# A two-layer gated cross-attention network on one core: rotation tables made inside the iterations of attention 0, and a new order of work with an f16 bias in attention 1

## The chip, the cores and the metric

The kernel runs on one core of a Trainium2 chip. The metric is device time in microseconds (us) of one execution; less is better. The engines are TensorE (PE, with its weight loads shown apart as PEld), VectorE (DVE), ScalarE (ACT), GpSimd (POOL) and SyncE (SP), which here only issues transfers. Each engine runs its own list of instructions in order and waits on semaphores that the others raise.

## The reference

4096 tokens of width 256 (64 sequences of 64) pass two layers, each of a cross-attention to a context of the same size and of a mixture of experts. Each is added to x behind a layer norm and times a tanh gate:

```python
x = x + tanh(g_xattn[0]) * attention0(layernorm(x), ctx)   # 16 heads of 128, 4 key heads, rms norm, rotation by position, no mask
x = x + tanh(g_ffn[0])   * experts0(layernorm(x))          # top 2 of 8, silu
x = x + tanh(g_xattn[1]) * attention1(layernorm(x), ctx)   # 16 heads of 16, mask, biases, its delta is layer-normed again
x = x + tanh(g_ffn[1])   * experts1(layernorm(x))          # top 2 of 12, capped
```

Attention 0 rotates queries and keys: `x * cos(emb) + rotate_half(x) * sin(emb)`, with emb = position times 64 frequencies. Queries and keys have positions of their own. Attention 1 ends in `delta = ctx @ Wo.T + bo` and a layer norm of delta.

## The kernel before

**Tiles and stages.** A tile is 128 tokens (two sequences), so there are 32 tiles. The program runs attention 0 over all tiles, then the experts of layer 0, attention 1 over all tiles (from 1402 us to 1694 in the profile), and the experts of layer 1. Each stage has one function, and in it one instruction list per engine. Matmuls that need more than f16 are done as three f16 products: high by high, high by low, low by high.

**Attention 0** (function attention0). Every engine runs iteration(t, p, c): projections, rotation and squares of tile t, softmax and weighing of tile p = t - 1, output projection and residual of tile c = t - 2. iteration(1, 0, None) is written out, then a loop runs over c from 0 to 29, then two more iterations are written out. PE's order in an iteration begins with the output projection of c, with x_turn(t), the transposes of the normed x, in it, and goes on with the projections k0, k1, q2, then scores and weighing of p, the projections q0, q3, q1, v1 (function project, L540), transposes, and v0. The projections share three PSUM banks (proj0 to proj2): k0, q0 and v1 all use proj2, and project waits until DVE and ACT have read the use before. Of the other engines' work in an iteration these matter here:

- DVE: statistics (L768 to L772) and standard_x (L778, writes xn) of t; normalize(p, w) (reciprocal L832, then E), rotate, low_out(p, w) (L843, the low halves of the output of p, which PE's output projection reads), sum_squares (L812).
- ACT: exponentials(p, w) (L1014), turned_P(p, w) (L1022), squares of the projections (L979 for keys, L985 for queries), turned_out (L1028). Its order in an iteration is: context, exponentials 0, high_x, exponentials 1, turned_P 0, squares k0, turned_P 1, turned_y, squares k1 and q2, turned_out 0, exponentials 2 and 3, squares q0 and q3, and so on.

**The rotation tables** (class RopeTables, L57 to L121). There are 64 columns of angles, two per tile (the positions of the queries and of the keys), each 64 frequencies wide. They are made in five parts, with edges at columns 0, 4, 20, 36, 52, 64, so part 0 serves tiles 0 and 1, part 1 tiles 2 to 9, and part 4, 12 columns wide, the last tiles. For a part, DVE reduces the angles in seven steps (reduce: L96 position times frequency; L98 and L99 rounding; L101 three times, which takes off the multiples of 2 pi; L102 the clamp), ACT makes the tables (sines: L112 Abs, L113 Sin, L115 Sin of the cosine), and SP stores them to DRAM (store), from where each tile's slice is loaded. One buffer holds angle, turns and table, so the parts follow each other. Parts 2 to 4 stand between the work of tile 0 and iteration(1, 0, None) on DVE (from L939), ACT (from L1111) and SP (L377). On DVE:

```python
            for k in range(2, len(rope.parts)):
                rope.reduce(dve, k)
            dve.wait_ge(ac_const, 2)
            iteration(1, 0, None)
```

and on ACT, where moved_rq(0) (L1006, writes rqT) stands just before:

```python
            for k in range(2, len(rope.parts)):
                rope.sines(act, k)
            act.wait_ge(const_in, 16 * 9)
            act.activation(tgate[:, :], gate[:, 0:1], ACT.Tanh).then_inc(ac_const, 1)
            act.wait_ge(ac_const, 1)
...
            act.activation(tgate[:, :], tgate[:, :], ACT.Copy, scale=1.0 / WSCALE).then_inc(ac_const, 1)
            iteration(1, 0, None)
```

The Tanh is L1114, the Copy behind it L1117; DVE waits for both.

**Attention 1** (function attention1). One helper, walk, gives every engine a pipeline of ten lags: iteration(g) works on tiles g[0] = n, g[1] = n - 1 and so on. Ten iterations are written out, a loop runs over 22 tiles, and nine more are written out. In an iteration the order on PE is: turn_y, turn_context (L1831), query_key (L1758), route (L1852), result (L1836 the bias, L1838 the output projection), weigh 0 (L1822), turn_x (L1774), weigh 1, value (L1758, 64-row halves of a bank), scores (L1809). The bias bo enters as a matmul of one row of ones with the f32 row bo, which opens the sum of result. The norm of the tile (xn) is made by DVE in standard_x from the mean and the root that POOL made in root_x (L1687 onward); the second norm (yn) is made by ACT in standard_y, for which POOL also makes a shift (function move, L1693).

Of the kernel before, what the change touches and what calls it, by code (L numbers as in the profile page):

```python
# [7 lines left out]
F16 = mybir.dt.float16  # L8
# [5 lines left out]
P = 128  # L14
# [33 lines left out]
class RopeTables:  # L48
# [33 lines left out]
    def reduce(self, dve, k):  # L82

        def chain(instruction):
            self.steps += 1
            instruction.then_inc(self.step, 1)
            dve.wait_ge(self.step, self.steps)
# [5 lines left out]
        if k:  # L93

            dve.wait_ge(self.made, 3 * k)
        chain(dve.tensor_tensor(y, self.pos_f[:, part, :].broadcast_to(shape), self.freq[:, :, :].broadcast_to(shape),  # L96
                                ALU.mult))
        chain(dve.tensor_scalar(r, y, 1.0 / TWO_PI, ROUND, ALU.mult, ALU.add))  # L98
        chain(dve.tensor_scalar(r, r, -ROUND, None, ALU.add))  # L99
        for pi in (PI_A, PI_B, PI_C):  # L100
            chain(dve.scalar_tensor_tensor(out=y, in0=r, scalar=-pi, in1=y, op0=ALU.mult, op1=ALU.add))  # L101
        dve.tensor_scalar(y, y, -3.1415925, 3.1415925, ALU.max, ALU.min).then_inc(self.reduced, 1)  # L102
# [75 lines left out]
def attention0(nc, NT, a, rope_dram, context_dram, wq, wk, wv, wo, weights, later, constants, const_done, ident, X, y1, logits):  # L178
# [21 lines left out]
    with ExitStack() as ctx:  # L200
# [105 lines left out]
        K, QK, QKV, ALL = 1, 5, 6, 10  # L306
        kv_out = sem("kv_out")
# [3 lines left out]
        def _(sp):  # L311
# [65 lines left out]
            for k in range(2, len(rope.parts)):  # L377
                rope.store(sp, k)
            load(2)
            sp.wait_ge(rope.stored, 16 * len(rope.parts))  # L380
            with sp.Fori(0, NT - 3) as c:
# [380 lines left out]
        def _(dve):  # L762
# [109 lines left out]
            def iteration(t, p, c):  # L872
# [66 lines left out]
            for k in range(2, len(rope.parts)):  # L939
# [10 lines left out]
        def _(act):  # L950
# [86 lines left out]
            def iteration(t, p, c):  # L1037
# [73 lines left out]
            for k in range(2, len(rope.parts)):  # L1111
                rope.sines(act, k)
# [1373 lines left out]
```

## Time and profile before

| | |
|---|---|
| median of 3 runs | 1812.05 us (1810.89 to 1814.98) |
| the profiled execution's own time | 1812.1 us |
| its span on the core | 1810.3 us, 46671 instructions |
| mean granted TensorE clock | 0.969 of full speed |
| busy: PE | 1690.6 us, 93% |
| busy: PEld | 1249.0 us, 69% |
| busy: DVE | 1245.4 us, 69% |
| busy: ACT | 1080.8 us, 60% |
| busy: POOL | 894.7 us, 49% |

The profile cuts the span into 40 slices of 45 us and gives the busy share of each in tenths, 9 for 90% and more:

```profile
PE   3199999999999999999997999999998799999799
DVE  6577777877778777787775824444444577877666
ACT  4476777767777677776775553333332466667343
PEclk8599999999999999999999999999999799999899
```

Slices 1 to 22 are attention 0, then come the experts of layer 0, attention 1 in slices 32 to 38, and the experts of layer 1. Busy shares are means over stages with different limits, so a stage is read by its own stretch.

### The profile page before, as it was taken

The numbers are of one execution on the slowest core, as the hardware profiler recorded it, in microseconds if no ns is written. First come the engines' busy times: TensorE is split into PE (matmuls) and PEld (weight loads), VectorE is DVE, ScalarE is ACT, GpSimd is POOL, SyncE is SP. The second block draws the span as 40 slices with busy tenths as digits, with TensorE's granted clock in tenths as the row PEclk, the third lists the DMA queues.
The fourth block names the chain that finished last, engine by engine and source line by source line (L and its number), as shares of the span: only waits on it lengthen the run. The fifth ranks groups of instructions, "written<-read, shape, count | busy, mean of one in ns | idle before, by whom it ended". The sixth has DMA issues, their size and how long they took to land. (4 is left out here: it accounts for less than half of the span.)

```text
span 1810.3 us, 46671 instructions
## 1 busy us (share of the span) xinstructions
PE 1690.6 (93%) x13736; PEld 1249.0 (69%) x13736; DVE 1245.4 (69%) x2674; ACT 1080.8 (60%) x3186; POOL 894.7 (49%) x1270
## 2 busy tenths in 40 slices
PE   3199999999999999999997999999998799999799
PEld 1177777777777777777776546666665688888477
DVE  6577777877778777787775824444444577877666
ACT  4476777767777677776775553333332466667343
POOL 4166767767677676776762012222220566665100
PEclk8599999999999999999999999999999799999899
DMA  5110110101101011010120631111111211111011
GB/s 184 67 31 20 38 31 25 38 19 38 33 24 38 19 38 33 23 38 19 38 63 10 209 116 58 59 59 59 59 59 42 60 45 52 43 48 34 1 33 62
DMA packets 108570, 88.85 MB, mean 49 GB/s; under 512 B 48113, under 2 KB 98930, under 8 KB 108498
## 3 DMA queue, kind: packets, MB, share of 16 engines
q1 hardware_dynamic: 102018, 70.14, 13.1%
q0 software_dynamic: 6480, 17.70, 3.6%
q8 instruction: 51, 0.84, 0.2%
q14 instruction: 21, 0.17, 0.0%
HBM read 61.70 MB, written 26.08 MB: 48 GB/s over the span
## 5 line engine op out<-in xcount | busy, mean ns | idle before, releaser
L1014 ACT ACTIVATE score<-score,nb,rqT 128x128 f32<-128x128 f32 x512 | 224.0, 449 | 1.3 <-DVE nb L826 1.3
L1388 POOL DMA_INDIRECT e_rows<-y,index x67 | 63.3, 944 | 256.8 <-PE e_turn_x L1416 256.8
L439 POOL TENSOR_TENSOR q<-q 128x512 f32<-128x512 f32 x128 | 159.1, 1274 | 21.0 <-DVE q L804 20.9
L843 DVE TENSOR_TENSOR attnT_lo<-outp,attnT_hi 128x512 f16<-128x512 f32 x128 | 87.7, 685 | 105.3 <-ACT attnT_hi L1028 105.3
L1492 ACT ACTIVATE e_iThi<-e_turn_i 128x512 f16<-128x512 f32 x71 | 42.4, 597 | 170.0 <-PE e_turn_i L1424 170.0
L655 PE MATMUL outp<-wo_hi,attnT_hi 128*128 128x256 f16 x512 | 140.6, 275 | 1.4 <-DVE attnT_lo L843 1.4
L655 PE MATMUL outp<-wo_lo,attnT_hi 128*128 128x256 f16 x512 | 140.3, 274 | 0.0
L655 PE MATMUL outp<-wo_hi,attnT_lo 128*128 128x256 f16 x512 | 140.2, 274 | 0.0
L622 PE MATMUL score<-kT,qT 128*128 128x128 f32 x1024 | 135.8, 276 | 0.0
L645 PE MATMUL outp<-PT,v 128*128 128x256 f32 x512 | 131.9, 380 | 3.8 <-DVE attnT_lo L843 3.8
L622 PEld LDWEIGHTS score<-kT,qT 128*128 128x128 f32 x1024 | 127.6, 193 | 1.7
L1014 ACT ACTIVATION_READ_ACCUMULATOR score<-score,nb,rqT 128x1 f32 x512 | 115.0, 225 | 0.0
L979 ACT ACTIVATE proj<-proj 128x128 f32<-128x128 f32 x256 | 69.2, 271 | 76.4 <-DVE k L804 72.7
L1432 PE MATMUL e_up<-e_w_hi,e_xThi 128*128 x284 | 108.2, 381 | 1.1 <-DVE e_xTlo L1511 1.1
L1432 PE MATMUL e_up<-e_w_lo,e_xThi 128*128 x284 | 108.3, 381 | 0.0
L1432 PE MATMUL e_up<-e_w_hi,e_xTlo 128*128 x284 | 108.1, 381 | 0.0
L465 POOL TENSOR_TENSOR rq<-rq,half_neg 128x8 f32<-128x8 f32 x64 | 105.0, 1641 | 5.0
L540 PE MATMUL proj<-wq_hi,kv_hi 128*128 128x512 f16 x256 | 98.3, 384 | 9.4 <-DVE wq_lo L169 6.9
L439 POOL TENSOR_TENSOR k<-k 128x512 f32<-128x512 f32 x64 | 84.3, 1317 | 42.2 <-DVE k L804 42.2
L1703 POOL DMA_INDIRECT a_rows<-sorted,a_now x64 | 63.7, 995 | 79.4 <-DVE X L1897 68.8
L645 PEld LDWEIGHTS outp<-PT,v 128*128 128x128 f32 x512 | 89.8, 191 | 15.3 <-ACT PT L1022 2.9
L540 PE MATMUL proj<-wq_hi,kv_lo 128*128 128x512 f16 x256 | 98.2, 384 | 0.0
(328 smaller groups left out, 5396.3 us busy)
## 6 DMA issues: line engine op xcount, KB each, us to landing
sorted<-e_result SPq DMA_DIRECT2D x71, 128.0 KB, 1.7
split_b_stage<-in_e_w SPq DMA_DIRECT2D x16, 512.0 KB, 4.4
raw<-rope_tables SPq DMA_DIRECT2D x192, 32.0 KB, 2.0
xt<-in_x SPq DMA_DIRECT2D x32, 128.0 KB, 2.3
ctx<-in_ctxT SPq DMA_DIRECT2D x32, 128.0 KB, 2.2
xres<-in_x SPq DMA_DIRECT2D x32, 128.0 KB, 2.1
y<-yn SPq DMA_DIRECT2D x32, 128.0 KB, 1.7
split_b_stage<-in_e_wo SPq DMA_DIRECT2D x8, 512.0 KB, 3.8
```

Of the source, the lines that this page charges most:

```text
L439: pool.tensor_tensor(y, y, z, ALU.add).then_inc(po_add, 1)
L465: pool.tensor_tensor(rq[:, part], rq[:, part], half_neg[:, part], ALU.pow).then_inc(po_r, 1)
L540: i = pe.matmul(out, left(c, a), right(c, b), start=(n == 0), stop=(n == len(steps) - 1))
L622: i = pe.matmul(score[w % 2][:, m * P:(m + 1) * P], qT[:, b, h:h + 2, :], kT[:, b, h // GROUP, :], start=True, stop=True)
L645: i = pe.matmul(outp[:, k * 256:(k + 1) * 256], v[:, b, g * HD0:(g + 1) * HD0], PT[:, w % 2, 2 * k:2 * k + 2, :], start=True, stop=True)
L655: i = pe.matmul(outp[:, 0:D], attnT[a][:, h, :, :], wo[b][:, h * D:(h + 1) * D], start=(h == 0 and a == b), stop=(h == H0 - 1 and a == 1))
L843: dve.tensor_tensor(attnT[1][:, part, w // 2, :], outp[:, :].rearrange("p (h s) -> p h s", h=2 * GROUP), attnT[0][:, part, w // 2, :], ALU ...
L979: i = act.activation(y, y, ACT.Square, accum_out=ssk[:, n * KV0 + h:n * KV0 + h + 1])
L1014: i = act.activation(part, part, ACT.Exp, bias=nb[:, w % 2, m:m + 1], scale=rqT[:, w // 2, pair:pair + 1], accum_out=es[:, w % 2, m:m + 1])
L1388: pool.indirect_dma_start(rows[:, t % SLOTS, :], None, y1, bass.IndirectOffsetOnAxis(ap=index[:, t:t + 1], axis=0)).then_inc(rows_in[t % S ...
L1432: i = pe.matmul(bank[:, 0:width], left[a][:, k, c * P:(c + 1) * P], right[b][:, bass.ds(e * (chunks * width) + c * width, width)], start=( ...
L1703: pool.indirect_dma_start(rows[:, k, :], None, sorted0, bass.IndirectOffsetOnAxis(ap=now[:, k:k + 1], axis=0)).then_inc(rows_in[k], 16)
```

## The change

Two things are changed. In **attention 0** parts 2 to 4 of the rotation tables no longer stand ahead of iteration(1, 0, None). The first nine turns of the loop are written out (TABLED = 9), and three turns make one part. In the first of three, DVE does steps 0 to 3 of the seven; in the second, steps 4 to 6; in the third, ACT makes the sines, behind turned_P(p, 0). SP stores the part in the turn after. In **attention 1** the order of work is new on PE, DVE, ACT and POOL, with other lags: ACT, not DVE, standardises x (POOL makes a shift for it too), and the bias is f16. It is held as 64 rows: rows 0 to 31 hold bo in f16, rows 32 to 63 the rest of bo times 2048, and the matrix of the other side has ones in row 0, 1/2048 in row 32 and zeros elsewhere. Three more DVE instructions make it.

RopeTables.reduce becomes seven calls of reduce_step(dve, k, step), each of which waits for the step before. DVE in attention 0:

```diff
+            def iteration(t, p, c, part=None, first=0):
...
+                def table(k):
+                    if part is not None and first + k < rope.STEPS:
+                        rope.reduce_step(dve, part, first + k)
...
                     maximum(p, 1)
+                    table(0)
                     normalize(p, 0)
...
                 if p is not None:
+                    table(1)
                     low_out(p, 2)
                 if t is not None:
                     sum_squares(t, 0)
                 if p is not None:
+                    table(2)
+                    table(3)
                     low_out(p, 3)
...
-            for k in range(2, len(rope.parts)):
-                rope.reduce(dve, k)
             dve.wait_ge(ac_const, 2)
             iteration(1, 0, None)
-            with dve.Fori(0, NT - 2) as c:
+            for c in range(TABLED):
+                part = c // EVERY + 2
+                iteration(c + 2, c + 1, c, part if c % EVERY < 2 and part < len(rope.parts) else None, 4 * (c % EVERY))
+            with dve.Fori(TABLED, NT - 2) as c:
                 iteration(c + 2, c + 1, c)
```

ACT in attention 0, whose loop is cut in the same way (a part where c % EVERY is 2):

```diff
                     exponentials(p, 1)
                     turned_P(p, 0)
+                if part is not None:
+                    rope.sines(act, part)
```

Attention 1: the bias, and standard_x, which leaves DVE for ACT:

```diff
-        row1 = sb("row1", [1, P])
+        row1 = sb("row1", [2 * LOW_AT, P], F16)
+        bo = sb("bo_parts", [2 * LOW_AT, D], F16)
...
-                pe.matmul(fin[:, D:2 * D], row1[:, :], k1.bo[:, :], start=True, stop=False)
+                pe.matmul(fin[:, D:2 * D], row1[:, :], bo[:, :], start=True, stop=False)
...
-                dve.tensor_scalar(xn[:, :], row(t), mv[:, 0, 0:1], rstd[:, 0:1], ALU.subtract,
-                                  ALU.mult).then_inc(v_sx, 1)
...
+                act.activation(xn[:, :], row(t), ACT.Identity, bias=shift[:, 0:1], scale=rstd[:, 0:1]).then_inc(a_sx, 1)
```

The order on PE in attention 1 is now: weigh 0, route, weigh 1, turn_x, value, scores, turn_context, turn_y, query_key, result. ACT's begins with standard_y, keep_value, standard_x, turned_context, high_y.

**ACT in attention 0.** The instructions of the written-out iteration before, from the second exponentials (score to es) through turned_P (PT), the squares of k0 (proj), turned_out (attnT_hi) and the exponentials 2 and 3 to the squares of q0 and q3 (sq):

```order
L1014 ACTIVATE score,es<-score,nb,rqT 128x128 x4
L1022 ACTIVATE PT<-turnB 128x512
L979 ACTIVATE proj,ssk<-proj 128x128 x4
L1022 ACTIVATE PT<-turnB 128x512
L979 ACTIVATE proj,ssk<-proj 128x128 x4
L985 ACTIVATE sq<-proj 128x512
L1028 ACTIVATE attnT_hi<-outp 128x8x64
L1014 ACTIVATE score,es<-score,nb,rqT 128x128 x8
L985 ACTIVATE sq<-proj 128x512 x2
```

and the same place in the changed kernel, in a turn with sines:

```order
L1057 ACTIVATE PT<-turnB 128x512
L125 ACTIVATE turns<-angle 128x1024
L126 ACT_TABLE_LOAD
L126 ACTIVATE table<-angle 128x16x64
L128 ACTIVATE table<-turns,half_pi 128x16x64
L1014 ACTIVATE proj,ssk<-proj 128x128 x4
L1057 ACTIVATE PT<-turnB 128x512
L1070 ACTIVATE ynT<-turnA 128x256
L1014 ACTIVATE proj,ssk<-proj 128x128 x4
L1020 ACTIVATE sq<-proj 128x512
L1063 ACTIVATE attnT_hi<-outp 128x8x64
L1049 ACT_TABLE_LOAD
```

Behind the first PT stand the three activations of a part with a load of tables before the first Sin, and a second load stands before the next exponentials. This comes three times, in the turns c = 2, 5 and 8.

**DVE in attention 0.** The end of an iteration before, from normalize(p, 3) (E) through sum_squares (ssq) to low_out (attnT_lo):

```order
L836 TENSOR_TENSOR E<-score,er 128x512
L812 TENSOR_REDUCE ssq<-sq 128x8
L843 TENSOR_TENSOR attnT_lo<-outp,attnT_hi 128x8x64
L812 TENSOR_REDUCE ssq<-sq 128x8
L843 TENSOR_TENSOR attnT_lo<-outp,attnT_hi 128x8x64
```

and in the changed kernel, in a turn with steps 0 to 3 (step 0 stands earlier, before normalize(p, 0)):

```order
L860 TENSOR_TENSOR E<-score,er 128x512
L836 TENSOR_REDUCE ssq<-sq 128x8
L101 TENSOR_SCALAR turns<-angle 128x1024
L867 TENSOR_TENSOR attnT_lo<-outp,attnT_hi 128x8x64
L836 TENSOR_REDUCE ssq<-sq 128x8
L103 TENSOR_SCALAR turns<-turns 128x1024
L106 SCALAR_TENSOR_TENSOR angle<-turns,angle 128x1024
L867 TENSOR_TENSOR attnT_lo<-outp,attnT_hi 128x8x64
```

One step now stands before low_out(p, 2) and two before low_out(p, 3).

**PE in attention 1.** The loop before, from the bias (a_bo) and output projection of result through weigh 0 (a_outp), turn_x (a_turn from a_xn) and weigh 1 to value (a_proj):

```order
L1836 MATMUL a_fin<-a_bo,a_row 128x256
L1838 MATMUL a_fin<-a_wo,a_cxT 128x256 x2
L1814 ISA
L1822 MATMUL a_outp<-a_vz,a_E 64x34 x8
L1772 REGISTER_ALU
L1774 MATMUL a_turn<-ident,a_xn 128x128 x2
L1814 REGISTER_ALU
L1822 MATMUL a_outp<-a_vz,a_E 64x34 x8
L1758 MATMUL a_proj<-a_wv_hi,a_cT 64x128
```

and in the changed kernel, from the same bias on:

```order
L1888 MATMUL a_fin<-a_bo_parts,a_row 128x256
L1890 MATMUL a_fin<-a_wo,a_cxT 128x256 x2
L1874 MATMUL a_outp<-a_vz,a_E 64x34 x8
L1904 MATMUL a_turn<-gate_hi,yThi 128x12
L1904 MATMUL a_turn<-gate_lo,yThi 128x12
L1904 MATMUL a_turn<-gate_hi,yTlo 128x12
L1904 MATMUL a_turn<-gate_hi,yThi 128x12
L1904 MATMUL a_turn<-gate_lo,yThi 128x12
L1904 MATMUL a_turn<-gate_hi,yTlo 128x12
L1874 MATMUL a_outp<-a_vz,a_E 64x34 x8
L1826 MATMUL a_turn<-ident,a_xn 128x128 x2
L1810 MATMUL a_proj<-a_wv_hi,a_cT 64x128
```

Between the two weighs now stands route (the six products of 12 columns) in the place of turn_x, and turn_x stands between weigh 1 and value, which followed each other directly before. The bias reads the f16 array bo_parts.

## Rows read from the trace of the kernel before

In the busy time by stretches (rows 1) the columns are the stretch in us from the span's start, its length, busy us and number of instructions (x) of PE, then the same of PEld, DVE, ACT and POOL, the mean granted clock, the DMA engines' busy share, and GB/s. In the orders of time (rows 2 to 9) they are start in us, duration in us, engine, line and operation, out<-in with the shape, the instructions in the row (x), and in brackets the idle time before it with its releaser. In the groups (rows 10) they are the count, busy us, mean ns of one, then the idle us before and what ended most of it.

**Rows 1.** busy time by stretches, in the loops of attention 0 and 1.

```profile
400.00:700.00 300.00, 300.00 (x2114) 227.29 (x2113) 234.89 (x462) 222.84 (x777) 214.96 (x287) 1.00 0.12 31
...
1500.00:1550.00 50.00, 50.00 (x785) 41.96 (x784) 39.65 (x115) 33.45 (x91) 32.20 (x60) 1.00 0.16 47
```

**Rows 2.** PE in order of time, the first transposes of tile 1.

```profile
88.19 0.66 PE L532 MATMUL turnA<-ident,xn 128*128 128x128 f32 x2 [36.86 <-DVE xn L778]
```

**Rows 3.** DVE in order of time, from the angles of part 2 to tile 1.

```profile
55.37 1.22 DVE L96 TENSOR_TENSOR angle<-pos_f,freq 128x1024 f32<-128x1024 f32 x1
...
58.08 3.74 DVE L101 SCALAR_TENSOR_TENSOR angle<-turns,angle 128x1024 f32<-128x1024 f32 x3
...
85.98 0.43 DVE L770 BATCH_NORM_STATS2 stats<-xt 128x6 f32<-128x256 f32 x1 [4.32 <-ACT tgate L1117]
```

**Rows 4.** ACT in order of time, the same stretch.

```profile
53.90 0.18 ACT L1006 ACTIVATE rqT<-turnA 128x16 f32<-128x16 f32 x1
...
62.58 1.06 ACT L112 ACTIVATE turns<-angle 128x1024 f32<-128x1024 f32 x1 [8.50 <-DVE angle L102]
...
64.49 1.13 ACT L115 ACTIVATE table<-turns,half_pi 128x1024 f32<-128x1024 f32 x1
...
84.12 1.28 ACT L1114 ACT_TABLE_LOAD   x1
```

**Rows 5.** DVE in order of time, an iteration of attention 0's loop.

```profile
308.04 0.69 DVE L843 TENSOR_TENSOR attnT_lo<-outp,attnT_hi 128x512 f16<-128x512 f32 x1 [1.52 <-ACT attnT_hi L1028]
...
311.60 0.69 DVE L843 TENSOR_TENSOR attnT_lo<-outp,attnT_hi 128x512 f16<-128x512 f32 x1 [1.74 <-ACT attnT_hi L1028]
...
316.38 0.18 DVE L832 RECIPROCAL er<-es 128x4 f32<-128x4 f32 x1 [0.83 <-ACT score L1014]
```

**Rows 6.** PE in order of time, the same loop.

```profile
312.91 0.28 PE L655 MATMUL outp<-wo_hi,attnT_hi 128*128 128x256 f16 x1
...
313.03 0.27 PE L655 MATMUL outp<-wo_lo,attnT_hi 128*128 128x256 f16 x1
...
331.55 0.38 PE L540 MATMUL proj<-wv_hi,kv_hi 128*128 128x512 f16 x1
```

**Rows 7.** ACT in order of time, the same loop.

```profile
319.29 0.61 ACT L1022 ACTIVATE PT<-turnB 128x512 f32<-128x512 f32 x1
...
322.21 0.26 ACT L979 ACTIVATE proj<-proj 128x128 f32<-128x128 f32 x1 [2.31 <-DVE k L804]
...
329.74 1.13 ACT L985 ACTIVATE sq<-proj 128x512 f32<-128x512 f32 x2
```

**Rows 8.** PE in order of time, an iteration of attention 1's loop.

```profile
1520.56 0.38 PE L1831 MATMUL a_fin<-ident,a_cx 128*128 128x128 f32 x2
...
1520.78 0.22 PE L1758 MATMUL a_proj<-a_xThi,a_wq_hi 128*128 128x128 f16 x1
...
1522.75 0.69 PE L1836 MATMUL a_fin<-a_bo,a_row 1*128 1x256 f32 x2
...
1523.38 1.13 PE L1838 MATMUL a_fin<-a_wo,a_cxT 128*128 128x256 f32 x4
...
1524.44 1.12 PE L1822 MATMUL a_outp<-a_vz,a_E 128*64 128x34 f32 x16
...
1525.49 0.44 PE L1774 MATMUL a_turn<-ident,a_xn 128*128 128x128 f32 x2
...
1525.86 0.94 PE L1822 MATMUL a_outp<-a_vz,a_E 128*64 128x34 f32 x13
...
1527.58 1.12 PE L1809 MATMUL a_score<-a_qT,a_kz 32*128 32x64 f32 x32
```

**Rows 9.** PE in order of time, attention 1, its second tile.

```profile
1429.34 0.22 PE L1758 MATMUL a_proj<-a_wv_hi,a_cT 128*64 128x128 f16 x1
...
1430.25 0.34 PE L1809 MATMUL a_score<-a_qT,a_kz 32*128 32x64 f32 x4
```

**Rows 10.** costliest groups of instructions, POOL's shift in attention 1.

```profile
L1693 POOL TENSOR_SCALAR a_shift<-a_mv,a_rstd 128x1 f32<-128x1 f32 x32 | 12.2, 381 | 6.6 <-POOL a_rstd L1687 6.6
```

More of the change, by code:

```diff
@@ L80, in prepare, with reduce_step @@
         self.steps = 2
[L82 to L87, printed above, removed]
+    STEPS = 7
+    def reduce_step(self, dve, k, step):
         part = self.parts[k]
@@ L92, in reduce @@
         y, r = self.angle[:, 0:n, :], self.turns[:, 0:n, :]
[L93 to L102, printed above, removed]
+        if step == 0:
+            if k:
+                dve.wait_ge(self.made, 3 * k)
+            i = dve.tensor_tensor(y, self.pos_f[:, part, :].broadcast_to(shape), self.freq[:, :, :].broadcast_to(shape),
+                                  ALU.mult)
+        else:
+            dve.wait_ge(self.step, self.steps)
+        if step == 1:
+            i = dve.tensor_scalar(r, y, 1.0 / TWO_PI, ROUND, ALU.mult, ALU.add)
+        if step == 2:
+            i = dve.tensor_scalar(r, r, -ROUND, None, ALU.add)
+        if 3 <= step <= 5:
+            pi = (PI_A, PI_B, PI_C)[step - 3]
+            i = dve.scalar_tensor_tensor(out=y, in0=r, scalar=-pi, in1=y, op0=ALU.mult, op1=ALU.add)
+        if step == 6:
+            dve.tensor_scalar(y, y, -3.1415925, 3.1415925, ALU.max, ALU.min).then_inc(self.reduced, 1)
+        else:
+            i.then_inc(self.step, 1)
+            self.steps += 1
+    def reduce(self, dve, k):
+        for step in range(self.STEPS):
+            self.reduce_step(dve, k, step)
     def sines(self, act, k):
@@ L376, in _ @@
             load(1)
-            for k in range(2, len(rope.parts)):
-                rope.store(sp, k)
+            sp.wait_ge(rope.stored, 32)
             load(2)
+            for c in range(TABLED + 1):
+                store(c)
+                load_res(c + 1)
+                load(c + 3)
+                part = c // EVERY + 1
+                if c and c % EVERY == 0 and part < len(rope.parts):
+                    rope.store(sp, part)
+                if c % 8 == 6 and c // 8 + 3 <= len(rope.parts):
+                    sp.wait_ge(rope.stored, 16 * (c // 8 + 3))
             sp.wait_ge(rope.stored, 16 * len(rope.parts))
-            with sp.Fori(0, NT - 3) as c:
+            with sp.Fori(TABLED + 1, NT - 3) as c:
                 store(c)
@@ L1118, in _ @@
             iteration(1, 0, None)
-            with act.Fori(0, NT - 2) as c:
+            for c in range(TABLED):
+                part = c // EVERY + 2
+                iteration(c + 2, c + 1, c, part if c % EVERY == 2 and part < len(rope.parts) else None)
+            with act.Fori(TABLED, NT - 2) as c:
                 iteration(c + 2, c + 1, c)
@@ L1708, in root_x @@
                 pool.wait_ge(v_stx, last(2, t, 2))
-                power(0, p_rx, t, 2)
+                if not (isinstance(t, int) and t == 0):
+                    pool.wait_ge(a_sx, last(1, t - 1, 1))
+                power(0, p_rx, t, 3)
+                move(0, p_rx, t)
             def root_d(t):
@@ L1875, in iteration @@
                     scores(g[4])
+                if g[5] is not None:
+                    turn_context(g[5])
+                if g[8] is not None:
+                    turn_y(g[8], (v_xlo, g[3]), (v_log, g[9]), (v_ylo, g[9]))
+                if g[3] is not None:
+                    query_key(g[3], (odd + 3) % 2)
+                if g[5] is not None:
+                    result(g[5])
             walk(pe, iteration)
@@ L1905, in mean_x @@
             def mean_x(t):
+                if not (isinstance(t, int) and t == 0):
+                    dve.wait_ge(p_rx, last(3, t - 1, 3))
                 dve.wait_ge(v_stx, last(2, t, 1))
@@ L1908, in mean_x @@
                 dve.bn_aggr(mv[:, 0, :], stats[:, 0, :]).then_inc(v_stx, 1)
-            def standard_x(t):
-                dve.wait_ge(p_rx, last(2, t, 2))
-                if not (isinstance(t, int) and t == 0):
-                    dve.wait_ge(e_x, last(1, t - 1, 1))
-                dve.tensor_scalar(xn[:, :], row(t), mv[:, 0, 0:1], rstd[:, 0:1], ALU.subtract,
-                                  ALU.mult).then_inc(v_sx, 1)
             def low_x(t):
@@ L2048, in _, with standard_x @@
             act.wait_ge(v_const, 10)
-            act.wait_ge(p_const, 6)
+            act.wait_ge(p_const, 8)
+            def standard_x(t):
+                act.wait_ge(p_rx, last(3, t, 3))
+                if not (isinstance(t, int) and t == 0):
+                    act.wait_ge(e_x, last(1, t - 1, 1))
+                act.activation(xn[:, :], row(t), ACT.Identity, bias=shift[:, 0:1], scale=rstd[:, 0:1]).then_inc(a_sx, 1)
             def standard_y(t):
```

132 lines of the change are left out of this document (66 added, 66 removed).

## The prediction

> **What bounds the kernel now.** I read the busy time by stretches first. In the loop of attention 0, TensorE (PE) is busy for 300.00 of 300 us, in that of attention 1 for 50.00 of 50, while VectorE (DVE), ScalarE (ACT) and POOL have room [rows 1]. So in both loops time is won only by less work on PE, and lost wherever PE is made to wait; nothing later gives such a wait back. Then PE's order of time around the start: there is one large hole, 36.86 us before the x_turn of tile 1, released by DVE's xn [rows 2]. DVE's own order shows why: from 55.37 us it reduces the angles of parts 2, 3 and 4, then stands 4.32 us for ACT's tgate before the statistics of tile 1 at 85.98 [rows 3]. ACT makes the sines of these parts, then loads the tables for Tanh at 84.12 [rows 4]. The hole is the angle work of parts 2 to 4, done by DVE and ACT in turns, with PE waiting.
>
> **The change, attention 0: the hole.** All of parts 2 to 4 leaves the start. ACT reaches Tanh right behind rqT, which ends at 53.90 + 0.18 = 54.08 [rows 4]. From the table load to the statistics it was 85.98 - 84.12 = 1.86 us [rows 3, 4], so the statistics now start at 54.08 + 1.86 = 55.94. DVE is free at 55.37, where its reduction began, so ACT ends this wait. What was at 85.98 is at 55.94: **-30.0 us**. The x, the context and the tables of tile 1 were asked for before this place in SP's list, and the tables that tiles 2 to 9 need are part 1, made long before, so no transfer takes the hole's place.
>
> **The change, attention 0: DVE's share of the moved work.** A part's seven steps are spread over two iterations. In the first of three, one step of 1.22 stands before normalize(p, 0), one of 0.7 before low_out(p, 2), and one of 0.7 with one of 3.74 / 3 = 1.25 before low_out(p, 3) [rows 3]. (The 0.7 is the last step, between the end of the 3.74 and ACT's start at 62.58 [rows 3, 4].) At these three places DVE waits 0.83, 1.52 and 1.74 us for ACT today [rows 5]. So normalize(p, 0) is 0.4 late, low_out(p, 2) not at all, low_out(p, 3) 0.2 to 0.3. The latter then ends at about 312.6 instead of 312.29 [rows 5], and PE asks for it at 312.91 [rows 6]. The second iteration inserts 1.25, 1.25 and 0.7 at the same places and fits as well. The lateness of 0.4 meets a waiting DVE further down. **0 us**, bounds 0 and 6 x 0.4 = 2.4.
>
> **The change, attention 0: ACT's share.** This one I do not find hidden. In every third iteration the sines stand behind turned_P(p, 0), which ends at 319.29 + 0.61 = 319.90; the squares of k0 start at 322.21, after 2.31 idle [rows 7]. The three activations of a part take from 62.58 to 64.49 + 1.13 = 65.62, that is 3.04 [rows 4]. The order of instructions shows a table load before the first Sin and another before the next Exp; one takes 1.28 [rows 4]. So the squares of k0 start at 319.90 + 3.04 + 1.28 = 324.22, 2.0 late. ACT has no wait between there and the squares of q0, and the Exp's load comes in between, so these start at 329.74 + 2.0 + 1.28 = 333.0 [rows 7], and the first of the two is done 0.6 later, at 333.6. PE wants that bank (proj2) for project v1 at 331.55 [rows 6] and must wait until ACT has squared q0 in it: 2.1 us of stall. Parts 2 and 3 cost 2.1 each; part 4 is 12 tables wide instead of 16, its sines 0.76 shorter, and costs 1.3. **+5.5 us**. Bounds: 0, if ACT catches up in waits I read too tightly, and 13, if each load costs twice its row. The Trainium skill (ScalarE: Activation LUTs, What ACT_TABLE_LOAD costs) states about 1283 ns for the load and about 1380 ns of drain besides, 2.66 us for a switch, and asks to batch by table set, which speaks against this change. The load's row agrees, and the drain is seen in none of my rows; by the page's price the six switches would add 8.3 us more and the sum below would be 1791.5.
>
> **The change, attention 1: the bias.** In the loop the two passes of the f32 bias hold PE from 1522.75 to 1523.38, 0.63 us [rows 8]. In f16 it is one pass of 256 columns; the f16 matmuls of that width start 0.12 apart in attention 0 [rows 6]. So 0.51 is saved per tile. That the weights are 64 rows instead of 1 changes no column count.
>
> **The change, attention 1: the order on PE.** Two things are lost. The matmuls of value write 64-row halves of a bank and begin before the last ones of weigh(1) are through: the two together last 1527.58 - 1525.86 = 1.72 us, where a weigh alone takes 1525.49 - 1524.44 = 1.05 [rows 8] and a value alone 1430.25 - 1429.34 = 0.91 [rows 9]. So today 0.24 overlaps, and turn_x now stands between them: +0.24. And route now stands between the two weighs. turn_x in that place takes 0.37 against 0.22 for the same pair of transposes in turn_context [rows 8]; so two changes of shape cost 0 to 0.15, and I take 0.10. The Trainium skill (TensorEngine Tiling (Array Packing), Key Properties) says that a change of tiling mode drains TensorE; the 0.37 agrees, and by that rule alone the whole 0.15 would be due, 1.6 us more over 32 tiles. Per tile: -0.51 + 0.24 + 0.10 = -0.17, times 32: **-5.4 us**, bounds -0.51 x 32 = -16.3 and 0.
>
> **The change, attention 1: the other engines.** standard_x moves from DVE to ACT, and POOL gains a shift, 0.38 plus 0.21 of waiting [rows 10]. The first tile's way to PE is longer by that 0.6, by ACT's slower instruction and by three more constants on DVE: **+1.0 us** once, bounds 0 and 2. In the loop I charge nothing: PE stays the bound [rows 1], and with standard_x ahead of turned_context on ACT, the context is still due on PE only after query_key.
>
> **The sum**, against the profiled execution's own 1812.1 us (span 1810.3), which is also the median of the runs, 1812.05: 1812.1 - 30.0 + 0 + 5.5 - 5.4 + 1.0 = **1783.2 us**.
>
> **The rivals.** First, PE's shapes cost nothing and the whole bias is won: 1812.1 - 30.0 + 5.5 - 16.3 + 1.0 = 1772.3. For it: PE is the bound in that loop. Against it: the 1.72 and the 0.37 of [rows 8]. Second, a change of tables costs ACT twice its row: each of the three iterations loses 2.56 more, 1783.2 + 7.7 = 1790.9. For it: the only load in these rows stands at the start, where ACT has little else to do, so what one costs amid an iteration is not shown. Against it: nothing in [rows 4] shows more than 1.28. Third, the one that ends slower: attention 0's iterations have no room at all, and every inserted instruction lengthens them. DVE's part is 62.58 - 55.37 = 7.2 us [rows 3, 4], in 2.75 parts 19.8; ACT's is 3.04 x 2.75 = 8.4 and 6 x 1.28 = 7.7; together 35.9 instead of the 5.5: 1783.2 + 30.4 = 1813.6, just slower, and measurably so if handing over costs more than 2 us besides. It decides from 34.4 us of cost on. Against it stand the waits of 0.83, 1.52, 1.74 and 2.31 us that the insertions meet [rows 5, 7]. That the change does not do what it says is excluded for the hole, since the instructions are seen to leave the start.
>
> **How the numbers follow.** My forecast gets 0.68, its own range 1778 to 1789; the first rival 0.13, the second 0.14, the third 0.03, and 0.02 is for what I do not see. The range that should hold the time 8 times in 10 runs from 1773 (little short of the first rival) to 1793 (past the second). A measurement of this kernel tells from no change what differs by about 0.2%, 3.6 us. Forecast and first two rivals are faster by far more, 0.95; from the third about half is within 0.2%, half slower. With the unseen split over the three: faster 0.96, same 0.02, slower 0.02.
>
> **What would show it.** The hole on PE before tile 1's x_turn shrinks from 36.86 to about 6.8 us. In the iterations with sines PE waits about 2 us at project v1 for ACT; two loads of 1.28 stand on ACT in each; elsewhere in attention 0 PE stays without a hole. In attention 1 the bias takes about 0.12 and a tile of the loop some 0.2 less than now, with no idle time on PE. I am wrong if PE's waits in those three iterations are near 0 or above 4 us, if the hole stays above 10 us because another wait takes its end, or if PE stands idle in attention 1's loop waiting for ACT.

## The result and the profile after

The changed kernel takes **1783.67 us** (median of 4 runs: 1783.48, 1776.70, 1784.66, 1783.86), the kernel before 1811.47 in the same comparison; the ratio is 0.9835, 95% interval 0.9806 to 0.9863. Forecast were 1783.2 us and a range of 1773 to 1793. The profiled execution took 1783.48 us, its span is 1781.7, 28.6 less than before. The total is right almost to the half microsecond, but only some of its terms are: two errors of 6 us cancel.

Four lines of the page after (span and busy times, and PE and the granted clock in 40 slices):

```profile
span 1781.7 us, 45868 instructions
PE 1683.6 (94%) x13704; PEld 1248.5 (70%) x13704; DVE 1242.4 (70%) x2645; ACT 1107.3 (62%) x3224; POOL 915.5 (51%) x1304
...
PE   3899999999999999999996999999998699999799
...
PEclk8899999999999999999998999999999599999899
```

The hole is gone from slice 2 of PE. The clock is new: the 32nd slice, where attention 1 begins, has a 5 (7 before). PE in order of time, at four places of attention 0:

```profile
58.04 0.66 PE L556 MATMUL turnA<-ident,xn 128*128 128x128 f32 x2 [6.84 <-DVE xn L802]
...
113.48 0.41 PE L631 MATMUL turnA<-rq,ident 128*64 128x8 f32 x8 [0.65 <-POOL rq L489]
...
157.05 0.38 PE L564 MATMUL proj<-wq_hi,kv_hi 128*128 128x512 f16 x1 [0.43 <-ACT sq L1020]
...
162.96 0.38 PE L564 MATMUL proj<-wv_hi,kv_hi 128*128 128x512 f16 x1 [1.50 <-ACT sq L1020]
```

The first answers to [rows 2]: 36.86 us have become 6.84, and what DVE waits for there is ACT's tgate, as forecast (DVE in order of time):

```profile
55.83 0.43 DVE L794 BATCH_NORM_STATS2 stats<-xt 128x6 f32<-128x256 f32 x1 [0.51 <-ACT tgate L1152]
```

Of PE's four rows the last two stand in the turn c = 2, with sines; the last is project v1, as forecast, and a shorter wait for the squares of q2 goes before it. The second, in the turn c = 0 with DVE's steps 0 to 3, was not forecast: PE waits for POOL.

A ledger from the starts of the same transposes in both traces (x_turn in attention 0, turn_x in attention 1; after minus before):

| up to | after - before, us | change in the stretch (minus is time won) |
|---|---|---|
| x_turn of tile 1 | -30.15 | -30.15 (the hole) |
| x_turn of tile 31 | -22.31 | +7.84: turns with sines 2.26 + 2.25 + 1.62, turns with steps 0 to 3 0.72 + 0.88 + 0.32, the rest -0.2 |
| end of attention 0 | -23.84 | -1.53 |
| first turn_x of attention 1 | -22.31 | +1.53 |
| turn_x of its fourth tile | -16.72 | +5.59 |
| turn_x of its last tile | -27.44 | -10.72 |
| end of attention 1 | -28.87 | -1.43 |

### ACT: the table loads, to the hundredth

ACT in order of time, turn c = 2:

```profile
148.45 0.61 ACT L1057 ACTIVATE PT<-turnB 128x512 f32<-128x512 f32 x1
148.92 1.08 ACT L125 ACTIVATE turns<-angle 128x1024 f32<-128x1024 f32 x1
150.02 1.28 ACT L126 ACT_TABLE_LOAD   x1
151.31 1.06 ACT L126 ACTIVATE table<-angle 128x1024 f32<-128x1024 f32 x1
152.28 1.13 ACT L128 ACTIVATE table<-turns,half_pi 128x1024 f32<-128x1024 f32 x1
153.32 0.25 ACT L1014 ACTIVATE proj<-proj 128x128 f32<-128x128 f32 x1
...
157.40 1.28 ACT L1049 ACT_TABLE_LOAD   x1
158.70 0.43 ACT L1049 ACTIVATE score<-score,nb,rqT 128x128 f32<-128x128 f32 x1
```

A load takes 1.28, as in [rows 4], and stands within 0.02 us of its neighbours on both sides. The squares of k0 come 1.96 late in the iteration (2.0 forecast), those of q0 3.3 late. The Trainium skill (ScalarE: Activation LUTs, What ACT_TABLE_LOAD costs) adds some 1380 ns of drain to a load; no trace here shows it.

### POOL: what DVE's steps really disturb

DVE in order of time, turn c = 0:

```profile
109.98 0.68 DVE L103 TENSOR_SCALAR turns<-turns 128x1024 f32<-128x1024 f32 x1
110.69 1.23 DVE L106 SCALAR_TENSOR_TENSOR angle<-turns,angle 128x1024 f32<-128x1024 f32 x1
111.84 0.68 DVE L867 TENSOR_TENSOR attnT_lo<-outp,attnT_hi 128x512 f16<-128x512 f32 x1
```

and POOL, first in the same stretch after, then at the same place of an iteration before:

```profile
107.58 1.64 POOL L489 TENSOR_TENSOR rq<-rq,half_neg 128x8 f32<-128x8 f32 x1
110.14 0.58 POOL L487 TENSOR_TENSOR rq<-ssq,eps_q 128x8 f32<-128x8 f32 x1 [0.92 <-DVE ssq L836]
110.80 2.63 POOL L489 TENSOR_TENSOR rq<-rq,half_neg 128x8 f32<-128x8 f32 x1
```

```profile
366.43 0.20 POOL L463 TENSOR_TENSOR rq<-ssq,eps_q 128x8 f32<-128x8 f32 x1 [1.29 <-DVE ssq L812]
366.71 1.64 POOL L465 TENSOR_TENSOR rq<-rq,half_neg 128x8 f32<-128x8 f32 x1
```

low_out(p, 3) is only 0.05 later in its iteration, so DVE itself is in time. But POOL's add lasts 0.58 instead of 0.20, to the end of step 2, and its power 2.63 instead of 1.64 beside step 3; the power of 107.58, with no step beside it, lasts 1.64 as ever. Of the 64 such powers in this trace three are longer, and they are those of the turns with steps 0 to 3: 2.63, 2.63, and 2.37 in the turn of part 4, whose steps are shorter; all others take 1.64 or 1.65. The power is what PE pays for, since PE needs its result for the transposes of rq: in the turn c = 1 the add also lasts 0.58, the power 1.65, and PE loses nothing.

The Trainium skill (SBUF — State Buffer, SBUF: two separate sides) states a rule that bears on this: DVE and GpSimd share a pair of ports, and of a GpSimd operation and a DVE operation in a 2-port mode, or one with two SBUF inputs (this only against a GpSimd operation that reads SBUF), the one that starts first holds the pair for its whole length. The 2.63 agrees: step 3 has two SBUF inputs, was under way when the power began, and had 1.12 us to go, and the power is 0.99 longer. Step 2 has one input; for the add's 0.58 it would have to run in a 2-port mode, which no run shows.

### Attention 1: the loop, and its start

PE in order of time, an iteration of the loop (of query_key, L1810, only the last matmul; value, scores, turn_context and turn_y left out):

```profile
1512.10 0.44 PE L1826 MATMUL a_turn<-ident,a_xn 128*128 128x128 f32 x2
...
1516.22 0.22 PE L1810 MATMUL a_proj<-a_cT,a_wk_lo 128*128 128x128 f16 x1
1516.38 0.28 PE L1888 MATMUL a_fin<-a_bo_parts,a_row 64*128 64x256 f16 x1
1516.59 1.13 PE L1890 MATMUL a_fin<-a_wo,a_cxT 128*128 128x256 f32 x4
1517.65 1.12 PE L1874 MATMUL a_outp<-a_vz,a_E 128*64 128x34 f32 x16
1518.70 0.18 PE L1904 MATMUL a_turn<-gate_hi,yThi 128*128 128x12 f16 x1
...
1518.94 1.12 PE L1874 MATMUL a_outp<-a_vz,a_E 128*64 128x34 f32 x16
1519.99 0.44 PE L1826 MATMUL a_turn<-ident,a_xn 128*128 128x128 f32 x2
```

By starts, against [rows 8]: the bias 0.21 instead of 0.63, a weigh 1.05 as before, turn_x 0.37 as before, route 0.24. The bias starts 0.15 to 0.16 behind the last matmul of query_key. Turn_x to turn_x is 7.89 us; before, the tiles alternate between 8.29 and 8.34.

Before, route took longer in the loop than in the iterations written out behind it. PE in the kernel before, route in the loop (first three rows) and behind it (the others, from the last matmul of query_key on):

```profile
1522.31 0.17 PE L1852 MATMUL a_turn<-gate_lo,yThi 128*128 128x12 f16 x1
1522.38 0.17 PE L1852 MATMUL a_turn<-gate_hi,yTlo 128*128 128x12 f16 x1
1522.54 0.18 PE L1852 MATMUL a_turn<-gate_hi,yThi 128*128 128x12 f16 x1
...
1662.71 0.22 PE L1758 MATMUL a_proj<-a_cT,a_wk_lo 128*128 128x128 f16 x1
1662.76 0.17 PE L1852 MATMUL a_turn<-gate_hi,yThi 128*128 128x12 f16 x1
1662.79 0.17 PE L1852 MATMUL a_turn<-gate_lo,yThi 128*128 128x12 f16 x1
1662.82 0.17 PE L1852 MATMUL a_turn<-gate_hi,yTlo 128*128 128x12 f16 x1
```

Its matmuls start 0.07 and 0.16 apart in the loop, 0.02 to 0.03 behind it. (There route starts 0.05 behind query_key, where the bias of the new order starts 0.15 behind it.) A matmul's duration (0.17) is longer than these distances, so the row of [rows 1] with PE busy 50.00 of 50 us hides such delays: the loop of before was not wholly PE's. A tile took 8.31 there on average, 7.93 in the iterations behind the loop: 0.38 of delays, 0.25 to 0.28 of them within route. What route waits for there is not shown.

The start is where the gain went. Busy time by stretches, with the granted clock (PE, PEld, DVE, ACT, POOL, PEclk, DMA share, GB/s): after, then before:

```profile
1396.00:1402.00 6.00, 4.15 (x58) 3.55 (x58) 1.60 (x5) 3.97 (x11) 3.63 (x6) 0.50 0.22 57
1402.00:1408.00 6.00, 6.00 (x61) 5.71 (x58) 3.00 (x8) 4.49 (x10) 2.26 (x4) 0.50 0.12 34
1408.00:1417.00 9.00, 9.00 (x89) 7.61 (x89) 3.34 (x8) 4.57 (x12) 2.73 (x6) 0.51 0.11 31
1417.00:1426.00 9.00, 9.00 (x155) 7.77 (x153) 6.65 (x20) 6.31 (x17) 4.37 (x8) 1.00 0.17 46
```

```profile
1413.00:1427.00 14.00, 10.71 (x113) 9.25 (x114) 7.57 (x21) 5.69 (x14) 6.85 (x10) 0.50 0.17 52
1427.00:1443.00 16.00, 15.91 (x255) 13.43 (x254) 10.13 (x28) 11.51 (x33) 7.69 (x13) 1.00 0.18 52
```

PE stood idle for 15.2 us ahead of the first tile (13.9 before) and begins at the lower level, 1.2 GHz. Before, it is back at 2.4 GHz 13.5 us after its first matmul; after, 26 us after it, though it is busy without a gap from 1402 on. From the second turn_x to the third and from the third to the fourth it takes 11.26 and 11.16 us instead of 8.40 and 7.97: 6.05 us lost. ("Half" below is the lower level.)

### The profile page after: what moved, and what is told of

It reads as the page before. It is cut to its first block and busy times, and to the rows that moved or that the text cites. A ratio compares the mean times of both kernels' runs of the same rounds, so it can differ in the third digit from the quotient of the medians.

```text
span 1781.7 us, 45868 instructions
## 1 busy us (share of the span) xinstructions
PE 1683.6 (94%) x13704; PEld 1248.5 (70%) x13704; DVE 1242.4 (70%) x2645; ACT 1107.3 (62%) x3224; POOL 915.5 (51%) x1304
## 3 DMA queue, kind: packets, MB, share of 16 engines
q1 hardware_dynamic: 102096, 70.20, 13.5%
## 5 line engine op out<-in xcount | busy, mean ns | idle before, releaser
L564 PE MATMUL proj<-wq_lo,kv_hi 128*128 128x512 f16 x256 | 98.2, 384 | 0.0
```

What stands on the lines that cost most here:

```text
L564: i = pe.matmul(out, left(c, a), right(c, b), start=(n == 0), stop=(n == len(steps) - 1))
```

## The experiments

The theory: the terms of the ledger are separate, and the first tiles' clock is no fixed price of the new order. The rivals are in the expectations. Times are compared with the kernel before, run on the same chip beside each; "one run" means that there is a single time and no interval.

**1 and 2. Each half alone.** The first undoes all hunks of attention 1 and its constants, the second all of attention 0, as with

```diff
-                pe.matmul(fin[:, D:2 * D], row1[:, :], bo[:, :], start=True, stop=False)
+                pe.matmul(fin[:, D:2 * D], row1[:, :], k1.bo[:, :], start=True, stop=False)
```

> The kernel before with the part of the change in attention 0 alone; attention 1 is as before. Theory A, the terms stand by themselves: the hole gives 30.2 us, the three turns with sines take 6.1 back and the turns with DVE's steps 1.9, the end of attention 0 gives 1.5, as the changed kernel's trace has them; so 1811.5 - 23.7 = 1787.8 us, and attention 1 costs what it did, with a stretch of some 24 us at the half clock at its start. Theory B, attention 1's longer stretch at the half clock (37.5 us in the changed kernel) comes from what went before it, not from its new order: then it is here too and costs about 6 more, 1794 us.

> The kernel before with the part of the change in attention 1 alone. Theory A, the new order itself brings the longer stretch at the half clock at attention 1's start: 1811.5 - 5.0 = 1806.5 us, a period of 7.89 us in the loop, and some 37 us at the half clock. Theory B, that stretch depends on how the work falls against the chip's own beat, and is long in some executions only: then about 24 us at the half clock here, and 1800.5 us, 6 less.

Attention 0 alone: 1787.71 us, ratio 0.9855 (0.9839 to 0.9872). Its first tiles have the clock of before, and from first to fourth turn_x take 22.2 us (22.3 before, 27.9 after): theory A. Attention 1 alone: 1802.39 us (1801.30 to 1806.06), ratio 0.9944 (0.9925 to 0.9963), period 7.89. The profiled one, 1801.3, has, by the clock's records, 20.5 us at half at the start in place of 37.5, and 22.0 from first to fourth tile. So the long stretch does not belong to the new order in every run: theory B, for the execution profiled. The product of the ratios is 0.980, some 6 us below the whole change's 0.9835 and just under its interval.

**3 and 4. The bias in the old order, and the new order with the old bias.** In the first only the bias's constants, its operands and the waits on them are changed; in the second

```diff
+        ones = sb("ones", [1, P])
...
+            pool.memset(ones[:, :], 1.0)
...
-                pe.matmul(fin[:, D:2 * D], row1[:, :], bo[:, :], start=True, stop=False)
+                pe.matmul(fin[:, D:2 * D], ones[:, :], k1.bo[0:1, :], start=True, stop=False)
```

> The kernel before, with only the bias of attention 1 in f16 (64 rows), the order of work as before. Theory A, the bias saves its 0.41 us on PE in every tile: the period in the loop falls from 8.31 to 7.90 and in the last iterations from 7.93 to 7.52; 32 x 0.41 = 13 us less, about 1798 us. Theory B, the loop before was held at 8.31 by PE waiting for the low half of y that DVE makes late, and not by PE's own work: then the saving turns into a longer wait before route, the loop stays at 8.2 to 8.3, only the iterations outside the loop gain 0.41, and the time is 1806 to 1809 us.

> The changed kernel with the bias of attention 1 in f32 again (one row of ones, as before), all else as changed. Theory A, in the new order PE is the bound and the bias costs what it lasts: the period in the loop rises from 7.89 to 8.30 us, some 13 us in all, about 1797 us. Theory B, something else bounds the new loop: the period stays below 8.1, and the time below 1790 us.

The bias alone, one run: 1802.75 us, as much won as by all of attention 1's change; the period falls to 7.87 in the loop and 7.52 behind it. Theory A in both places; the delays at route stay, but do not grow. The new order with the f32 bias: the period is 8.30, theory A again. Its time of 1823.58 (one run) fits neither theory: in that execution the half clock lasted through the first seven tiles. Busy time by stretches there:

```profile
1390.00:1399.00 9.00, 5.03 (x60) 4.13 (x60) 3.68 (x11) 3.67 (x11) 4.75 (x7) 0.69 0.14 38
1399.00:1470.00 71.00, 71.00 (x670) 60.05 (x666) 29.11 (x80) 31.77 (x79) 26.79 (x53) 0.50 0.12 34
```

71 us at the lower level with PE busy in all of them.

**5. No table loads.**

```diff
-        act.activation(self.table[:, 0:n, 1, :], y, ACT.Sin).then_inc(self.made, 1)
+        act.activation(self.table[:, 0:n, 1, :], y, ACT.Sin if k < 2 else ACT.Copy).then_inc(self.made, 1)
...
-        act.activation(self.table[:, 0:n, 0, :], r, ACT.Sin, bias=self.half_pi[:, :], scale=-1.0).then_inc(self.made, 1)
+        act.activation(self.table[:, 0:n, 0, :], r, ACT.Sin if k < 2 else ACT.Identity, bias=self.half_pi[:, :], scale=-1.0).then_inc(self.made, 1)
```

> The changed kernel, with Copy and Identity in place of Sin for parts 2 to 4 (the rotation tables of tiles 10 to 31 then hold angles and not sines), so that ACT does the same three activations at the same place and loads no tables. Theory A, the loads are what PE's stall consists of: the three activations, 3.0 us, are 0.7 longer than the 2.3 of idle time they meet, which ACT's later slack takes up; the turns c = 2, 5 and 8 fall from 30.50, 30.50 and 29.86 us to 28.24 to 28.4, and 6 us are saved. Theory B, the activations make the stall and the loads lie in ACT's idle time: these turns stay above 29.5 us.

The turns c = 2, 5 and 8 take 28.24 us each: theory A. The time is 1775.64 us (one run), 8.0 below the median of the changed kernel; 6.1 of them are these turns. The same activations (ACT in order of time) now cost PE nothing:

```profile
148.44 1.08 ACT L125 ACTIVATE turns<-angle 128x1024 f32<-128x1024 f32 x1
149.39 1.08 ACT L126 ACTIVATE table<-angle 128x1024 f32<-128x1024 f32 x1
150.34 1.17 ACT L128 ACTIVATE table<-turns,half_pi 128x1024 f32<-128x1024 f32 x1
```

**6. The same work in six turns.**

```diff
-        EVERY = 3
+        EVERY = 6
+        STEPS_AT = {0: (0, 1, 2), 1: (3, 4, None), 2: (5, 6, None)}
...
-                    rope.sines(act, part)
+                    rope.sine_step(act, part, step)
```

> The changed kernel with a part of the tables spread over six turns instead of three: DVE's steps 0, 1, 2 in the first, 3 and 4 in the second, 5 and 6 in the third, none together before low_out(p, 3); on ACT Abs in the fourth, one Sin in the fifth, the other in the sixth, each Sin with its own two table loads. Theory A, what counts is how late ACT reaches the squares of q0, and PE's 0.7 us in the turns with DVE's steps comes from POOL, whose power for rq lasted 2.6 instead of 1.6 us beside the two steps before low_out(p, 3): one load and one Sin, 2.3 us, fit the idle time before the squares of k0, the second load makes q0 1.3 late, of which 1.1 is slack, so each of the six Sin turns costs about 0.2 and the others nothing; attention 0 gives back 1 to 2 us instead of 8.0, and the time is 6 to 7 us below the changed kernel's, about 1777 us. Theory B, a switch of tables stalls PE by itself, wherever it stands: 12 loads instead of 6 double the 6.1 us, and the time is 1784 to 1790 us.

1776.24 us, ratio 0.9790 (0.9773 to 0.9807): theory A. There are twelve loads instead of six, and the six Sin turns cost 0.32 to 0.35 each (0.2 expected), 2.0 in all where it was 6.1. The turns with DVE's steps cost nothing, and POOL's power, with no step beside it any more, is back at its length (the add before it still lasts 0.58):

```profile
111.25 1.65 POOL L497 TENSOR_TENSOR rq<-rq,half_neg 128x8 f32<-128x8 f32 x1
```

**7. Work for PE ahead of attention 1.** Ahead of PE's first wait:

```diff
+            for n in range(36):
+                pe.matmul(fin[:, :], wq[0][:, 0:P], wq[0][:, 0:512], start=True, stop=True)
```

> The changed kernel with 36 more matmuls of 512 f16 columns on PE at the start of attention 1, ahead of its first wait, whose sums nobody reads; they fill PE's 15.2 us of idle time there with 7.8 us of work at the full clock, 15.6 at half. Theory A, the half clock of attention 1's first tiles follows from PE standing idle and then working in small pieces: the stretch of 37.5 us at half falls to 15 or less, the third and fourth tile take 8 us instead of 11, and the time falls by about 6 us to 1777. Theory B, the length of that stretch has nothing to do with PE's work before it: tiles three and four stay at 11 us and the time at 1783 or above.

It fits neither theory wholly, and the time is nearer to B's. In the profiled execution (1778.46 us) tile four came 24.8 us after tile one and no longer 27.9, but the median is 1782.70 and three of four runs lie above 1782. There the clock rose under the added work, and fell again as the first tile began, for 17 us.

**8 to 10, and 12. Weighs in one go.** By experiment 3 the reordering is worth next to nothing. Where value met weigh 1 in the old order, matmuls to the two halves of a bank stood 0.03 us apart. Here the two weighs are mixed so on purpose:

```diff
+            def weigh_both(t):
...
+                        for b in range(NB):
+                            i = pe.matmul(outp[b * S:(b + 1) * S, m * STRIDE:(m + 1) * STRIDE], E[:, b, r, h, :],
+                                          vz[:, b, m, :], start=True, stop=True)
```

> The changed kernel with the two weighs of a tile in attention 1 made in one go, matmul by matmul in turns (their outputs are the two 64-row halves of a bank), then route, value, turn_x, scores and the rest as changed. Theory A, matmuls to the two halves run beside each other, as the old order showed where weigh 1 met value (0.03 us apart instead of 0.066): the pair takes 1.1 to 1.3 instead of 2.1 us, and the period of the loop falls from 7.89 to between 6.9 and 7.3, where DVE, busy 6.6 us per tile, comes near. Theory B, only unlike matmuls overlap, or the weighs now wait for the second exponentials: the period stays at 7.6 or above.

1776.21 us (one run). The mechanism is theory A's, the time nearer to B's: PE in order of time,

```profile
1568.47 1.13 PE L1887 MATMUL a_outp<-a_vz,a_E 128*64 128x34 f32 x32 [0.31 <-ACT a_E L2126]
1569.53 0.18 PE L1918 MATMUL a_turn<-gate_hi,yThi 128*128 128x12 f16 x1
```

32 matmuls in 1.06 us, where 16 took 1.05; the Trainium skill (TensorEngine Tiling (Array Packing), Key Properties) says that tiles work independently, and this agrees. But PE now waits 0.3 for the exponentials and about as much for a_cx, and the period is 7.58 to 7.78. So two swaps, together with experiment 6:

```diff
-                if g[3] is not None:
-                    keep_query(g[3])
                 if g[4] is not None:
                     exponentials(g[4], 1)
+                if g[3] is not None:
+                    keep_query(g[3])
```

and normalize ahead of low_x on DVE.

> The kernel of the spread tables with the woven weighs, and two swaps against the waits that the woven kernel showed: on ACT both exponentials ahead of keep_query, on DVE normalize ahead of low_x. Theory A, PE's 0.3 us before the weighs and 0.4 before turn_context are those two orders: PE's own work of an iteration is 6.85 us, and the period comes to 6.9 to 7.2; 28 tiles by 0.7 to 1.0 less than 7.89 is 20 to 28 us, so 1750 to 1757 us. Theory B, another engine is the bound as soon as PE is shorter (DVE is busy 6.3 us per tile at 7.68, POOL 5.7): the period stays at 7.4 or above and the time at 1763 or above.

**1766.04 us**, ratio 0.9735 (0.9713 to 0.9757), the fastest of this study. The gain over experiment 6 is 10 us, but the two swaps missed: theory B. The period is still 7.55 to 7.77, since ACT's keep_key is now late in their place:

```profile
1568.99 0.22 PE L1817 MATMUL a_proj<-a_wv_hi,a_cT 128*64 128x128 f16 x1 [0.43 <-ACT a_kz L2150]
```

Experiment 10 puts 54 of experiment 7's matmuls ahead of attention 1 in this kernel, experiment 12 puts route first and turn_x ahead of value.

> The same with 54 matmuls of 512 f16 columns ahead of attention 1's first wait, 11.7 us at the full clock, so that PE's idle time before the first tile falls from 15 to 3 us or less; with 36 of them 4.8 us were left and the clock fell again as the first tile began. Theory A, what is left of idle time decides: no half clock before the fourth tile, or under 7 us of it, and 3 to 6 us less than the kernel without them. Theory B, the first tiles' own gaps (PE is busy 3.8 of the first 6 us) bring the half clock anyway: 17 us or more of it behind the first tile, and no gain of more than 2 us.

> The kernel of the spread tables and woven weighs, with PE's order route, weighs, turn_x, value: yTlo is there 0.6 us before the weighs begin, and value now stands 0.37 later, when ACT's keep_key is through. Theory A, the 0.43 us that PE waited before value goes: a period of 7.2 to 7.35, 9 to 12 us less than the 1766, so 1754 to 1757. Theory B, another wait takes its place (DVE's logits before turn_x): 7.55 or above, and 1764 or more.

Experiment 10: 1769.63 us, ratio 0.9753 (0.9730 to 0.9776), not faster: theory B. In its profile PE was busy for 13.34 of the 13.4 us ahead of the first turn_x, then for 1.89 of 6 us, and then came 17 us at half (0.50 from 1397 to 1408). Tile one also starts 0.8 later, behind the filling matmuls. Experiment 12: 1767.83 us, ratio 0.9749 (0.9733 to 0.9765), theory B: 6.9 behind the loop but 7.9 in it, where route waits 0.6 for the low half of y (and its matmuls start 0.08 and 0.13 apart again, as in the loop of before, which hints that the delays there came with such a wait).

**11. The change without its new order.** Tables as in the change, the bias as in experiment 3.

> The changed kernel with attention 1's order of work as it was before, on every engine: what is left of the change is the tables in attention 0 and the f16 bias. Theory A, the new order gives nothing beyond what it takes: it ends PE's wait before route in the loop and loses the overlap of weigh 1 with value in every tile; the period is 7.87 in the loop and 7.52 outside, and the time the changed kernel's 1783.7 within 5 us, or less, since the first tiles had the half clock for 24 us in all runs of the old order so far: 1776 to 1780. Theory B, the new order is worth its 0.4 us per tile beside the bias: 1790 us or more.

**1776.02 us** (1774.16 to 1776.94), ratio 0.9790 (0.9774 to 0.9806): theory A, at its lower end. The period is 7.82 in the loop and 7.52 behind it, against 7.89 in both with the new order, and the first four turn_x span 21.8 us instead of 27.9. By the medians the changed kernel is 7.7 us slower than it would be without its new order. Most of that is the clock at the start: the changed kernel's one run of 1776.70 is level with these, so what is shown is that the new order wins nothing.

## Why the prediction was right, and where it was wrong

**The hole, -30.0.** Measured -30.15. The step held to the letter: ACT's Tanh behind rqT became the end of the wait, and 6.84 us are left (6.8 forecast).

**DVE's share, 0 with bounds 0 and 2.4.** Measured 1.9. The step that failed is "low_out(p, 3) 0.2 to 0.3 [late]", with DVE's own lateness as the only danger. It was 0.05 late, and that the 1.9 lies within the bounds is luck. The price came through POOL, which the prediction did not look at: it costed DVE's steps against DVE's waits, and not against what POOL does beside them. Experiment 6 takes the steps away from the power, and the 1.9 goes with the power's length.

**ACT's share, +5.5.** Measured 6.1 (2.26, 2.25 and 1.62 for 2.1, 2.1 and 1.3). The chain held: load, three activations, second load, squares of q0, project v1. A part of the stall stands one projection earlier. Experiment 5 shows that without the loads there is no stall, since the activations alone fit; experiment 6, that a load costs PE what it delays and not a price of its own. With that the second rival (twice the row) falls.

**Attention 1, -5.4 from -0.17 per tile.** Measured in the loop: -0.43. Two terms held, one was mis-sized and one was missing. The lost overlap of weigh 1 and value is 1.05 + 0.93 - 1.72 = 0.26, for 0.24 forecast. The changes of shape cost the 0.10 that was put down, but at another place: route takes 0.24 between the weighs and 0.23 where no weigh stood beside it, while the bias now starts 0.15 behind query_key, where route started 0.05 behind it. The bias saves 0.42, not 0.51: the distance of 0.12 was taken between two f16 matmuls of 128 rows, and here one of 64 rows with an f32 one behind it takes 0.21; which of the two makes the difference is not shown. Missing were the 0.38 of delays in the loop of before, most of them at route, which PE's full busy share hid and which the new order ends. Together, -0.42 + 0.26 + 0.10 - 0.38 = -0.44; behind the loop, where there were no delays, -0.06, and measured is 7.89 for 7.93. From the fourth tile to the last 10.7 us were won. The first rival, with shapes that cost nothing, is out by the 0.36. Experiments 3 and 11 show that the f16 bias alone gives as much or more, and experiment 4 that the new order with the old bias has the old period: what it wins at route it pays at value and ahead of the bias.

**The first tile, +1.0.** From the end of the experts to the first turn_x it is 15.23 instead of 13.86 us: +1.4.

**Not in the sum at all: the clock at attention 1's start,** 6.05 us, from the second tile to the fourth. Without it the changed kernel would have come out near 1777, where one of its four runs did (1776.70, mean clock 0.981 for 0.975; it was not the profiled one, so its start is not seen). The range from 1773 would still have held that, the forecast's own range from 1778 would not. That what was missed in the loop and what was lost to the clock have the same size is luck. The +1.53 before attention 1, mostly the first tile's 1.4, and the -1.53 at the end of attention 0, for which the sum has no term, cancel by luck too; the latter goes with a stretch of 3.4 us at half clock that the kernels with the old tables have there and those with the new don't, and its cause stays open.

**The third rival**, no room in attention 0, is out: of 35.9 us of moved work 8.0 reached PE.

**What stays open** is what decides how long the half clock lasts. All four profiles with the old order in attention 1 have 24 us of it at the start; those with the new order, without woven weighs or filling, have 20.5, 34 (twice), 37.5 and 89. The new order had the shortest and the longest of these, so that its first tiles invite the long ones is a guess that no run here isolates, and filling PE's idle time did not cure it.

## What to carry to other kernels

A moved instruction is to be costed against what the other engines do beside it, as POOL beside DVE here, and not only against its own engine's waits. A busy share of 100% on PE does not say that PE is the bound: compare the period in the loop with that of the same work where the others have less to do, and look at the distances between matmuls. When a change bundles a cheaper instruction with a new order, time each alone; here the order cost what the bias did not need.

## What the runs showed of the hardware

- Beside DVE operations between SBUF tiles, a POOL add of 8 columns lasted 0.58 instead of 0.20 us and a power 2.63 instead of 1.64; beside the other DVE work of all turns the power kept its 1.64 or 1.65.
- Matmuls of 34 columns that write the two 64-row halves of one bank in turns run two at a time: 32 in 1.06 us, where 16 to one half took 1.05.
- In the execution of experiment 4 PE shows busy without a gap for 71 us and was granted 1.2 GHz in all of it.
- A load of ACT's tables takes 1.28 us and leaves no gap beside it; twelve of them, with the sines spread over six turns, cost 2.0 us where six, with all sines of a part in one turn, cost 6.1.
